# The next batch's load, first norms, projections and copies by head issued beside the end of the last layer

### What does this kernel compute?

```python
x = L0_attn_x                                  # (16, 512, 128)
xn = _layernorm(x, axis=-1)
x = x + _L0_attn_ref(xn, ...) + _L0_ffn_ref(xn, ...)
...                                            # layers 1 and 2
xn = _layernorm(x, axis=-1)
x = x + _L3_attn_ref(xn, ...) + _L3_ffn_ref(xn, ...)

def _L0_attn_ref(x, Wq, Wk, Wv, Wo):
    q, k, v = (_split_heads(x @ W.T, b, s) for W in (Wq, Wk, Wv))   # 16 heads of 8
    q_c, k_c = q - q.mean(-1, keepdims=True), k - k.mean(-1, keepdims=True)
    cov = einsum('bhqd,bhkd->bhqk', q_c, k_c) / d
    var = einsum('bhqo,bhko->bhqk', q_var, k_var) / d
    return softmax(cov + var) @ v ... @ Wo.T
def _L0_ffn_ref(x, ...):
    h = _rms(x, n1_w)                          # its own attention, with RMS norms of q and k by head
    q, k, v = _rms(heads(wq), qn_w), _rms(heads(wk), kn_w), heads(wv)
    ...
def _L3_attn_ref(x, ...):                      # attention across the heads of one token, then
    ...                                        # conn = x + out; conn + relu(norm(conn) @ W1.T + b1) @ W2.T + b2
```

### What was edited?

The head becomes a set of small steps, run once ahead of the loop for batch 0 and then inside each batch's tail for the batch after it (batch 15 runs it for batch 0 again, unused). The load of the next x is issued at the start of a batch, into new tiles of its own (`N`). On each engine the steps stand at fixed places between the steps of the tail. SyncE issues the copies by head of "l0" before the store, and waits for the store in the next batch only. The parts of k for "f0" move to the tile `pair`, and some buffers and banks are numbered anew. Parts of the diff (line numbers left out):

```diff
+            def load(source):
+                sp.dma_start(nt.rearrange("p (k c) -> p k c", k=NT), source.rearrange("o (k p) c -> p (o k) c", p=P)).then_inc(x_loaded, 16)
...
             sp.wait_ge(prepared, 4)
+
+            load(x_in[0:1, :, :])
+            gather("l0", range(NSLOT), "first")
+            variances("first")
+            sp.wait_ge(batch_ended, 4)
+            sp.wait_ge(x_loaded, 16)
+            sp.wait_ge(gathered_a, gat[0].n)
...
+            sp.sem_inc(stored, 16)
+            sp.sem_inc(batch_begun, 1)
+
             with sp.Fori(0, NB) as b:
-                sp.dma_start(tok[:, :, :], x_in[bass.ds(b, 1), :, :].rearrange("o (k p) c -> p (o k) c", p=P)).then_inc(x_loaded, 16)
-                gather("l0", range(NSLOT))
-                variances()
-                arrived("l0")
+                load(x_in[bass.ds((b + 1) & (NB - 1), 1), :, :])
                 for g in range(GROUPS):
                     gather("f0", (0, 1) if g == 0 else (2, 3) if g == 1 else (g + 2,))
                     place_peaks("l0", g)
                 arrived("f0")
                 for g in range(GROUPS):
                     place_peaks("f0", g)
+                sp.wait_ge(stored, 16)
+                sp.sem_clear(stored)
                 distances()
                 gather("l1", range(NSLOT))
...
                 sp.wait_ge(mixed, len(INDEX) * UNITS)
                 sp.dma_start(late, wall_in[:, LATE:LATE + LATE_COLS]).then_inc(late_loaded, 16)
+                wait_for(sp, "g_cleared")
+                gather("l0", range(NSLOT), "next")
+                variances("next")
                 wait_for(sp, "a_store")
                 sp.dma_start(out[bass.ds(b, 1), :, :].rearrange("o (k p) c -> p (o k) c", p=P), tok[:, :, :]).then_inc(stored, 16)
 
-                sp.wait_ge(stored, 16)
                 sp.wait_ge(x_loaded, 16)
                 sp.wait_ge(late_loaded, 16)
                 sp.wait_ge(batch_ended, 4)
...
                     sp.sem_clear(s)
                 sp.sem_inc(batch_begun, 1)
+            sp.wait_ge(stored, 16)
...
+            def x_turned(t):
+                te.wait_ge(x_loaded, 16)
+                turn_back(lambda k: nt[:, k * P:(k + 1) * P], ps[2], f"p_{t}_x")
+
...
+            def l0_products(t):
+                wait_for(te, f"v_{t}_xn")
+                did(mm(ps[4][:], W("a0_wq"), nxn), f"p_{t}_l0_q")
+                did(mm(ps[5][:], W("a0_wk"), nxn), f"p_{t}_l0_k")
+                for k in range(NT):
+                    ins = mm(ps[7][:, k * P:(k + 1) * P], nxn[:, k * P:(k + 1) * P], W("a0_wv"))
+                did(ins, f"p_{t}_l0_v")
+
...
+            def f0_squares(t):
+                wait_for(te, f"a_{t}_f0_ksq", f"v_{t}_vv")
+                did(mm(ps[6][:], W("head_mean"), B[:, 8, :]), f"p_{t}_f0_kms")
+                wait_for(te, f"a_{t}_f0_qsq")
+                did(mm(ps[1][:], W("head_mean"), B[:, 9, :]), f"p_{t}_f0_qms")
+
+            for step in (x_turned, x_mean, x_var, l0_products, r1_var, l0_vars, f0_qk, f0_values, f0_squares):
+                step("first")
...
             with te.Fori(0, NB) as b:
-                idle(4, 10)
-                te.wait_ge(x_loaded, 16)
-                turn_back(lambda k: tok[:, k, :], ps[0], "p_x")
-
-
-                norm("n0", xT[:], ps[0], ps[1], "v_x", spare=4)
-                wait_for(te, "v_n0")
...
-                idle(2, 20)
-                wait_for(te, "v_l0_vp", "v_f0_qn", "a_f0_v", "a_l0_v")
                 attend(["l0", "f0"])
...
+                x_turned("next")
                 for k in range(NT - 1):
                     wait_for(te, f"v_a3_w{k}", f"g_a3_w{k}")
...
+                    if k == 0:
+                        x_mean("next")
+                    elif k == 1:
+                        x_var("next")
+                idle(7, 8)
+                l0_products("next")
+                r1_var("next")
                 turn_back(lambda k: tok[:, k, :], ps[3], "p_a3_oT", "v_a3_o")
-                idle(7, 2)
+                l0_vars("next")
                 wait_for(te, "a_a3_oT")
-                did(mm(ps[2][:], W("a3_wo"), B[:, 0, :]), "p_a3_out")
-                idle(7, 2)
-                norm("n5", x1[:], ps[3], ps[4], "v_a3_conn", spare=7)
+                did(mm(ps[3][:], W("a3_wo"), B[:, 0, :]), "p_a3_out")
+                f0_qk("next")
+                wait_for(te, "v_a3_conn")
+                did(mm(ps[3][:], W("mean128"), x1[:]), "p_n5_mean")
+                f0_values("next")
+                wait_for(te, "a_n5_sq")
+                did(mm(ps[3][:], W("mean128"), B[:, 18, :]), "p_n5_var")
+                f0_squares("next")
                 wait_for(te, "v_n5")
-                dense("a3_w1", lambda k: hT[:], 1, 4, (0, 1, 2, 3), "p_a3_h", "v_f3_x")
+                dense("a3_w1", lambda k: hT[:], 1, 4, (0, 2, 3, 7), "p_a3_h", "v_f3_x", "a_next_r1_rstd", "a_next_f0_v")
                 wait_for(te, "a_a3_h")
-                dense("a3_w2", lambda k: B[:, 4 + k, :], 4, 1, (4,), "p_a3_y")
-                idle(7, 5)
+                dense("a3_w2", lambda k: B[:, 4 + k, :], 4, 1, (0,), "p_a3_y")
+                idle(3, 5)
                 wait_for(te, "v_out")
                 for k in range(NT):
-                    ins = te.transpose(ps[0][:, k * P:(k + 1) * P], xT[:, k * P:(k + 1) * P], W("ident"))
+                    ins = te.transpose(ps[2][:, k * P:(k + 1) * P], xT[:, k * P:(k + 1) * P], W("ident"))
                 did(ins, "p_store")
                 pe.steps["p_total"] = pe.n
                 te.sem_inc(batch_ended, 1)
-                te.wait_ge(batch_begun, b + 1)
+                te.wait_ge(batch_begun, b + 2)
...
+            def x_copy(t):
+                wait_for(v, f"p_{t}_x")
+                did(v.tensor_copy(nx, ps[2][:]), f"v_{t}_x")
+
...
+            def l0_copies(t):
+                wait_for(v, f"p_{t}_l0_q")
+                did(v.tensor_scalar(B[:, 10, :], ps[4][:], 1.0 / D, None, ALU.mult))
+                wait_for(v, f"p_{t}_l0_k")
+                did(v.tensor_copy(B[:, 11, :], ps[5][:]), f"v_{t}_l0_k")
+
+            def l0_split(t):
+                split(B[:, 10, :], lambda i: qp[:, i, :], scratch(0), f"v_{t}_l0_qp")
+
+            def r1_scale(t):
+                norm_end(f"{t}_r1", nh, nxn, rstd=nt, gain=W("f0_n1"))
+
+            vv = B[0:H, 1:3, :].rearrange("p a t -> p (a t)")
+
+            def l0_vars(t):
+                wait_for(v, f"p_{t}_l0_kv")
+                did(v.tensor_scalar(B[0:H, 1, :], ps[6][0:H, :], 1.0 / D, None, ALU.mult))
+                did(v.tensor_copy(B[0:H, 2, :], ps[1][0:H, :]), f"v_{t}_vv")
+
...
+            def f0_norms(t):
+                head_norm(f"{t}_f0", "k", ps[5][:], W("f0_kn"), k0, B[:, 8, :])
+                head_norm(f"{t}_f0", "q", ps[4][:], W("f0_qn"), q0, B[:, 9, :])
+                split(q0, f0_q, scratch(0), f"v_{t}_f0_qp")
+
+            for step in (x_copy, x_center, x_scale, l0_copies, l0_split, r1_scale, l0_vars, vars_split, f0_norms):
+                step("first")
...
                     mixture(k)
+                    if k < NT - 1:
+                        (x_copy, x_center, x_scale)[k]("next")
                 own()
                 wait_for(v, "a_a3_oo")
                 did(v.tensor_reduce(B[:, 6, 0:NT * H], B[:, 8, :].rearrange("p (q d) -> p q d", d=D), AX.X, ALU.add), "v_a3_ss")
+                l0_copies("next")
                 wait_for(v, "a_a3_rs")
...
+                l0_split("next")
+                r1_scale("next")
                 wait_for(v, "p_f3_y")
                 did(v.scalar_tensor_tensor(xT[:], ps[0][:], W("f3_s", 2, 1), xT[:], ALU.mult, ALU.add), "v_f3_x")
                 wait_for(v, "p_a3_out")
                 own()
-                did(v.scalar_tensor_tensor(x1[:], ps[2][:], W("a3_bo"), xn[:], ALU.add, ALU.add), "v_a3_conn")
-                norm("n5", x1[:], hT[:], ps[3], gain=W("a3_g2"), shift=W("a3_b2"))
+                did(v.scalar_tensor_tensor(x1[:], ps[3][:], W("a3_bo"), xn[:], ALU.add, ALU.add), "v_a3_conn")
+                l0_vars("next")
+                wait_for(v, "p_n5_mean")
+                own()
+                did(tt(B[:, 17, :], x1[:], ps[3][:], ALU.subtract), "v_n5_c")
+                vars_split("next")
+                norm_end("n5", hT[:], B[:, 17, :], gain=W("a3_g2"), shift=W("a3_b2"))
+                f0_norms("next")
                 wait_for(v, "p_a3_y")
...
                 v.sem_inc(batch_ended, 1)
-                v.wait_ge(batch_begun, b + 1)
+                v.wait_ge(batch_begun, b + 2)
...
                 for k in range(1, NT):
                     weights(k)
+                    if k == 2:
+                        x_square("next")
+                x_rstd("next")
+                r1_square("next")
                 wait_for(sc, f"p_a3_w{NT - 2}", f"v_a3_s{NT - 1}")
                 own()
                 did(fn(B[:, 8, 0:(NT - 1) * P], ps[1][:, 0:(NT - 1) * P], ACT.Square))
...
```

(235 more changed lines are left out.)

18 lines of the change are left out of this document (removed).

### Where does the old version spend its time?

How to read it: one execution, slowest core, us unless ns; L and a number is a source line. 1 busy time by engine, 2 the same in 40 slices (tenths; PEclk the granted TensorE clock), 3 DMA queues, 4 the chain that set the end, 5 groups by cost and what they waited for, 6 DMA issues and landing times. The chain is left out here.

```text
span 10114.7 us, 127876 instructions
## 1 busy us (share of the span) xinstructions
PE 7503.6 (74%) x50810; PEld 3340.9 (33%) x50954; DVE 5593.2 (55%) x7116; ACT 4124.3 (41%) x7523; POOL 2018.5 (20%) x2174
## 2 busy tenths in 40 slices
PE   6778777787777877777777777777777777777777
PEld 2333333333233332333323333233332333323333
DVE  4564645647456474564745646456464564645646
ACT  3434434344443444434444344343443434434343
POOL 1120311203112031121311203112031120311203
PEclk8888887888878888788887888888888788888888
DMA  1100001000110001000010100101001000010110
GB/s 53 22 15 10 15 17 22 16 9 15 19 21 16 8 15 20 19 16 10 14 22 17 16 13 11 24 16 16 13 11 24 16 16 13 11 24 16 16 15 10
DMA packets 152143, 170.28 MB, mean 17 GB/s; under 512 B 27760, under 2 KB 148592, under 8 KB 148944
## 3 DMA queue, kind: packets, MB, share of 16 engines
q1 hardware_dynamic: 151504, 161.52, 8.8%
HBM read 47.16 MB, written 4.19 MB: 5 GB/s over the span
## 5 line engine op out<-in xcount | busy, mean ns | idle before, releaser
L1430 ACT ACTIVATE B<-psum 128x512 f32<-128x512 f32 (+3 forms) x4096 | 1872.3, 519 | 2035.8 <-PE psum L518 708.7
L924 DVE TENSOR_REDUCE neg_maxes<-psum 128x2 f32<-128x1024 f32 (+3 forms) x2048 | 1995.1, 1020 | 946.2 <-PE psum L473 413.5
L423 PE MATMUL psum<-B,wall 128*128 128x512 f32 (+2 forms) x4128 | 1705.0, 559 | 838.2 <-POOL B L1796 325.4
L423 PEld LDWEIGHTS psum<-B,wall 128*128 128x128 f32 (+1 forms) x4128 | 760.4, 236 | 1491.5 <-issue 417.1
L535 PE MATMUL psum<-B,V 128*18 128x512 f32 (+3 forms) x8192 | 1026.5, 576 | 22.7 <-ACT B L1430 22.7
L1756 POOL TENSOR_TENSOR B<-B 128x512 f32<-128x512 f32 x512 | 644.7, 1267 | 977.8 <-DVE B L1218 977.8
L1718 POOL CAST peak_parts<-peakT 16x128 bf16<-16x128 f32 x256 | 71.6, 280 | 3387.2 <-DVE peakT L935 3387.2
L435 PE MATMUL psum<-masks 128*128 128x512 bf16 x2032 | 530.5, 400 | 146.3 <-issue 134.9
L508 PE MATMUL psum<-Q,K 51*128 51x512 bf16 (+3 forms) x2048 | 533.3, 333 | 95.5 <-ACT B L1430 62.1
L423 PE MATMUL psum<-B,Q 128*128 128x512 f32 x1024 | 544.4, 659 | 44.3 <-DVE wT L1264 44.3
L470 PE MATMUL psum<-K,Q 48*128 48x128 bf16 (+3 forms) x2048 | 439.7, 344 | 179.3 <-DVE neg_maxes L924 84.1
(11 more groups left out here) (320 smaller groups left out, 12784.5 us busy)
## 6 DMA issues: line engine op xcount, KB each, us to landing
Q<-qp SPq DMA_DIRECT2D x576, 64.0 KB
K<-kp SPq DMA_DIRECT2D x576, 64.0 KB
Q<-in_w SPq DMA_DIRECT2D x16, 2048.0 KB, 7.4
Q<-B SPq DMA_DIRECT2D x192, 64.0 KB
K<-B SPq DMA_DIRECT2D x192, 64.0 KB
Q<-peak_parts SPq DMA_DIRECT2D x768, 4.0 KB
wall<-in_w SPq DMA_DIRECT2D x2, 2048.0 KB, 9.6
tok<-in_x SPq DMA_DIRECT2D x16, 256.0 KB, 3.7
```

Source lines behind the costliest of these rows:

```text
L423: return te.matmul(dst, lhsT, rhs, start=first, stop=last)
L924: v.tensor_reduce(neg_maxes[:, :].rearrange("p (g f x) -> p g f x", g=GROUPS, f=2)[:, g, :, k], ring(n)[:, :, 0:w], AX.X, ALU.max, negate= ...
L1430: fn(prob[:, u % 2, j, lo:T], second_bank(m)[:, lo:T], ACT.Exp).then_inc(exped, 1)
```

### How long did it take before?

| what | value |
|---|---|
| measured time, median of 3 | 10129.36 us (10109.44 to 10144.33) |
| profiled execution, its own time | 10116.48 us |
| profiled execution, span | 10114.7 us |
| mean granted TensorE clock | 0.843 |
| busy: TensorE / VectorE / ScalarE / GpSimd | 74% / 55% / 41% / 20% of the span |
| first and last issue of the 16 loads of x | 52.8 us, 9486.9 us |

### What happened to the run time?

Faster: a run takes 5.5% less time than it did.

| | before | after |
|---|---|---|
| measured, median of 4 | 10133.32 us (10109.44 to 10144.33) | 9568.49 us (9566.70 to 9584.82) |
| ratio, with its 95% interval | | 0.9449 (0.9429 to 0.9469) |
| profiled execution, time and span | 10116.48 us, 10114.7 us | 9569.32 us, 9567.5 us |
| busy: TensorE / VectorE / ScalarE / GpSimd | 74 / 55 / 41 / 20% | 75 / 59 / 43 / 21% |
| mean granted TensorE clock | 0.843 | 0.850 |

A forecast was written before the change was run, and what follows sets the result against it. The prediction took a chain across engines to bound each batch boundary, not any one engine. It summed 10129 - 15 x (48.3 - 11) + 19 = 9588 us, with 560 us for the product, range 9500 to 9700 us.

The forecast's parts named there:

- the boundary is a chain across engines and no engine's work: Between batches: from the store's issue to the next batch's first score matmul, 53.8 us pass, bound across engines, 15 times.
- VectorE's 18 us fit in the tail, at a cost: In each batch's tail: 18.0 us of VectorE head work, about half in waits, the rest lengthening it; 11 us per batch.
- 5.5 us of the boundary stay, as the store is awaited no more: At each batch boundary: store's issue, semaphore clearing and restart remain, 5.5 us in all, so up to 48.3 us go.
- the restart: At the batch boundary, from the load to the first matmul: read as 3.1 us in the kernel before.
- land just under the longer tail: At the batch's end: SyncE's last copy by head, landing 9 us after issue before the change, lands just under the longer tail.
- The sum: Over the whole kernel: 15 x (48.3 - 11) = 560 us less, plus 19 us, from 10129 to 9588 us.
- 19 us were added: Outside the 15 intervals: about 11 us for the last, longer tail and 8 us for the head ahead of the loop.
- The way to the other side: In the tail: in-order waits prevent overlap, each tail grows by over 48 us, about 10,180 us; chance of slower 0.03.

### Why was the prediction right, and which of its steps were not?

The main cause of the gain is that the next batch's head (its load of x, norms, projections and copies of q and k) runs inside the waits of the last layer's end, the tail. With every other part of the change kept but the head put behind the tail, the kernel took 10121.32 us, against 10137.08 us of the kernel before in the runs beside it (ratio 0.9980). The changed kernel took 9568.49 us (ratio 0.9449).

- **That the boundary is a chain across engines and no engine's work: right.** The forecast read 53.8 us from the store's issue to the first score matmul, in 44 us of which the busiest elementwise engine worked 18.0 us. In the mean of the 15 intervals the stretch from the store to VectorE's first reduction of the scores fell from 53.29 to 8.64 us, with the busy times of the elementwise engines within 1% of what they were.
- **That VectorE's 18 us fit in the tail, at a cost: right as a mechanism, and the cost was sized too high.** The forecast let about half of the 18 us lengthen the tail, since head steps stand in front of tail steps on each engine, and then gave 11 us per batch, where half is 9. It was 7.1 us: from the first mixing step of the last attention to the residual sum 43.25 us became 50.61 us, from there to the last sum it was 0.4 us less, and to the store 0.2 us more. With the head put behind the tail the first of these stretches took 43.19 us again. Of the cost, 4.7 us lie between the attention's output and the residual sum, where ScalarE's squares and TensorE's and VectorE's l0 steps stand ahead of the output projection; which of these binds was not tried apart.
- **That 5.5 us of the boundary stay, as the store is awaited no more: this step failed.** With 3.1 us for the restart it left 2.4 us from the store's issue to the next load of x, 2.4 us less than it had read, and put nothing in the place of the dropped wait. Measured in the mean were 4.51 us before and 4.54 us after. The wait for the store was smaller than that: 19.0 us in 16 batches, 1.2 us each. And the copies by head (SyncE's copies of q and k into `Q` and `K`), which the forecast expected to land just under the longer tail, land after it: SyncE waits for them in 15 of 16 batches, 22.8 us in total. With half of these copies left out, and so with neither wait, the same stretch was 3.16 us, still more than 2.4. With the store awaited again it was 4.92 us, so the dropped wait by itself is worth 0.38 us a batch.
- **What this step cost the forecast.** This stretch was 2.1 us longer than forecast. The restart, from the load to the first score matmul, took 3.44 us in the mean, 0.3 us more than the 3.1 us that were read up to a filler matmul of the kernel before. And 1.2 us come from the one boundary that the forecast read, which by the cut of the means is 54.50 us long where the mean is 53.29. The boundary gave 44.65 us where 48.3 were forecast.
- **The sum.** Per interval 48.3 - 11 = 37.3 us were forecast and 44.65 - 7.54 = 37.1 us measured (7.1 us of tail and 0.4 us in the rest of the batch). Two errors of about 3.5 us cancelled, and that was luck. For what is outside the 15 intervals 19 us were added, and 9.4 us were measured, as the head ahead of the loop brought the first scores only 1.9 us later (101.60 against 99.72 us). The forecast of 9588 us is 20 us above the median, inside its range, and near it partly by this cancelling. Between the medians lie 565 us and between the two profiled executions 547 us; the kernel before varies by 35 us from run to run and its profiled execution is among the shorter, so these 18 us are not assigned to the change.
- **The way to the other side**, in-order waits that keep the head from overlapping at all, didn't come: the tail grew by 7.1 us and not by 48.

The granted clock explains little of the gain. Its mean moved from 0.843 to 0.850. The stretch between the first scores and the last layer's mixing, which the change leaves as it was, took 510.91 us before and 511.33 us after, and the end of the tail, from the residual sum to the last sum, became 0.4 us shorter.

### What carries over to other kernels?

In a loop whose iterations end in a barrier over all engines, look at the stretch from the last store to the first full-rate work: if it is long and every engine is mostly idle in it and in the tail before it, put the next iteration's head into the tail, step by step on each engine, with buffers and banks of its own. The other parts of the change, with the head not interleaved, left 0.2% here: what they took off the boundary, 5.4 us a batch, was lost elsewhere. When a wait is dropped, ask which event becomes the last one in its place: here the copies by head took the store's place. Leaving half of them out shortened the boundary by 1.4 us; issuing them all earlier was not tried. Before counting on a dropped wait, read how long the engine really waited there: in the kernel before the store took 2.3 us to land, and the wait for it was 1.2 us.

### What did the runs show of the hardware?

A product on VectorE with both inputs in SBUF took 2.09 us beside a GpSimd product and 0.68 us with one input in PSUM, at the same place. The Trainium skill, "SBUF — State Buffer", section "Who interferes with whom", says that a VectorE instruction with two SBUF inputs contends with a GpSimd instruction that reads SBUF, and that what the two share is an exclusive lock. The trace agrees: the product started 1.10 us after GpSimd's start and ended 0.55 us after its end, where the same product ahead of the loop, with no GpSimd instruction beside it, took 0.69 us. That an instruction is three times as long on an engine without gaps is still no proof that it costs time: here TensorE's chain was as late, and with the factor in PSUM the kernel took 9573.51 us against 9568.49 us.

The copies by head in the first tail were done earlier than those in the later ones. While the copies of q and k ran (24.5 to 11 us ahead of the store), DMA moved 81 GB/s in the first tail and 68 to 70 GB/s in each of the other 15, at the same busy share of 0.56 to 0.57, and at the first boundary the load followed the store after 3.2 us instead of some 4.6. No run tells why.
